# Network operations of VectorE placed anew among the half steps of two interleaved LSTMs

### Which function is being tuned?

```python
def step(carry, xw_t):                       # both layers
    prev_h, prev_c = carry
    i, f, o, g = jnp.split(xw_t + prev_h @ Wh, 4, axis=1)
    next_c = sigmoid(f) * prev_c + sigmoid(i) * tanh(g)
    next_h = sigmoid(o) * jnp.tanh(next_c)
    return (next_h, next_c), next_h

# first network: route each token to 1 of 64 tiles, then a small spline
cluster_gates = _calibrate(xf @ cluster_sigs.T, knot_values, temperature)
cluster_idx = jnp.argmax(cluster_gates, axis=-1)
tile_gates = _calibrate(xf @ sigs.T, knot_values, temperature)
local_idx = jnp.argmax(gates_of_that_cluster, axis=-1)
tile_idx = cluster_idx * TPC + local_idx
h = jax.nn.gelu(xf @ compress_w1 + compress_b1, approximate=False)
comp = jnp.tanh(h @ compress_w2 + compress_b2)
hh = jax.nn.relu(jnp.einsum('ni,nig->ng', comp, spline_w1[tile_idx]) + spline_b1[tile_idx])
mag = jnp.einsum('ng,ngo->no', hh, spline_w2[tile_idx]) + spline_b2[tile_idx]
y = layernorm(xf + mag * directions[tile_idx] * output_scale[0]) * norm_gamma + norm_beta

# second network
s = jnp.einsum('btd,dm->btm', x, Win) + bin_
h = jax.nn.relu(s[..., None] * W1 + b1)      # 16 knots for each of 64 columns
g = jnp.einsum('btmh,mh->btm', h, W2) + b2
out = jnp.einsum('btm,md->btd', g, Wout) + bout

x = x + network0(lstm0(x, cond_1024))
x = x + network1(lstm1(x, cond_1024))
```

### What was edited?

Only the places change, and what they force. The routing of the first network starts one half step earlier and ends in half 7; its two compression sums stand in slot 0 of half 7; the statistics of the norm go to slot 0 of half 10. The eight sums of the second network start in half 10 and end in half 23, which is half 7 of the next round. Its output product goes from half 6 to half 10 and its last sum from (6, 2) to (11, 0), except for the chunk before the last; an input group of the first LSTM goes from half 10 to half 6, and the bias sets of the two LSTMs trade places. The output product gets columns of its own in the bank.

```diff
-ROUTE_AT = [(1, 1), (1, 2), (2, 0), (2, 1), (2, 2), (3, 0), (3, 1), (3, 2), (4, 0), (4, 1), (4, 2), (5, 0), (5, 1), (5, 2),
-            (6, 0), (6, 1), (7, 1)]
-SPLINE_AT = [(8, 1), (8, 2), (9, 0), (9, 1), (10, 1), (11, 1), (12, 1)]
+ROUTE_AT = [(0, 1), (0, 2), (1, 0), (1, 1), (2, 0), (2, 1), (2, 2), (3, 0), (3, 1), (4, 0), (4, 1), (4, 2), (5, 0), (6, 0),
+            (6, 1), (7, 0), (7, 0)]
+SPLINE_AT = [(8, 1), (8, 2), (9, 0), (9, 1), (10, 0), (11, 1), (12, 1)]
 AGGREGATE_AT = (10, 2)
-INNER_AT = [(12, 2), (13, 1), (14, 1), (14, 2), (15, 1), (16, 1), (18, 1), (20, 1)]
-OUT_AT = (6, 2)
-
-FIRST_X_AT, L0_X_AT = [9, 10, 11, 12], [10, 12]
+INNER_AT = [(10, 1), (12, 2), (13, 1), (14, 2), (15, 1), (21, 1), (22, 2), (23, 1)]
+INNER_END_AT = [(10, 1), (12, 2), (13, 1), (14, 2), (15, 1), (18, 1), (20, 1), (21, 1)]
+OUT_AT, OUT_END_AT = (11, 0), (6, 2)
+
+FIRST_X_AT, L0_X_AT = [9, 10, 11, 12], [6, 12]
...
-FFN1_END_AT, FFN1_IN_AT = 6, [8, 9]
+FFN1_END_AT, FFN1_LAST_END_AT, FFN1_IN_AT = 10, 6, [8, 9]
...
-TANHS_AT, GELU_AT, S1_AT = (1, 0), (2, 1), (9, 0)
+TANHS_AT, GELU_AT, S1_AT = (0, 0), (2, 1), (9, 0)
...
-RELU_AT = [(10, 0), (11, 0), (12, 0), (14, 0), (15, 0), (16, 0), (18, 0), (19, 0)]
-
-BIAS0_AT, BIAS1_AT = [(6, 0), (8, 1)], [(4, 0), (5, 0)]
+RELU_AT = [(10, 0), (11, 0), (12, 0), (14, 0), (15, 0), (17, 0), (18, 0), (19, 0)]
+
+BIAS0_AT, BIAS1_AT = [(4, 0), (5, 0)], [(6, 0), (8, 1)]
...
-                if half == FFN1_END_AT and c2.real and c2.n < LAST:
+                if half == (FFN1_LAST_END_AT if c2.n == LAST - 1 else FFN1_END_AT) and c2.real and c2.n < LAST:
 
                     pe.wait_ge(inner_step, c2.count(HALF, HALF))
-                    pe.matmul(ps_d[:, 0:D], inner[:, :], wout2[:, :], start=True, stop=False, skip_group_check=True)
-                    pe.matmul(ps_d[:, 0:D], ones3[:, :], biasb[:, CH:], start=False, stop=True,
+                    if not c2.first:
+                        pe.wait_ge(o_ready, c2.count(1))
+                    if c1.real and c1.n < LAST and half == FFN1_END_AT:
+                        pe.wait_ge(s1_ready, c1.count(1, 1))
+                    pe.matmul(out_ps, ones3[:, :], biasb[:, CH:], start=True, stop=False, skip_group_check=True)
+                    pe.matmul(out_ps, inner[:, :], wout2[:, :], start=False, stop=True,
                               skip_group_check=True).then_inc(ffn1_ps_ready, 1)
...
                     else:
-                        pe.wait_ge(o_ready, c1.count(1))
+                        pe.wait_ge(s1_ready, c1.count(1))
+                    if c1.n > 1:
+                        pe.wait_ge(o_ready, c1.count(1, -1))
```

More of the change, by code:

```diff
@@ L263, in build @@
         ps_d = ps("ps_d", [128, 512])
-        turn_ps, h_tok_ps = ps_b[:, 0:128], ps_c[:, 256:256 + D]
+        turn_ps, h_tok_ps, out_ps = ps_b[:, 0:128], ps_c[:, 256:256 + D], ps_d[:, TOK:TOK + D]
         w_lstm0_x = sem("w_lstm0_x")
@@ L1160, in add_up @@
                     dve.wait_ge(out_stored[r.parity], c2.pairs(16))
-                summed = ps_b if c2.n == LAST else ps_d
-                nc.vector.tensor_tensor(o_tok[r.parity][:, :], summed[:, 0:D], x1_tok[c2.quarter][:, :], ALU.add).then_inc(o_ready, 1)
+                summed = ps_b[:, 0:D] if c2.n == LAST else out_ps
+                nc.vector.tensor_tensor(o_tok[r.parity][:, :], summed, x1_tok[c2.quarter][:, :], ALU.add).then_inc(o_ready, 1)
             def last_knots():
@@ L1198, in fill @@
                 for c, at in ((c1, half), (c2, half + 2 * STEPS)):
-                    for j in steps_at(INNER_AT, at, which):
+                    for j in steps_at(INNER_END_AT if c.n == LAST - 1 else INNER_AT, at, which):
                         if c.real and c.n < LAST:
                             inner_sum(c, j)
-                if (half, which) == OUT_AT and c2.real and c2.n < LAST:
+                if (half, which) == (OUT_END_AT if c2.n == LAST - 1 else OUT_AT) and c2.real and c2.n < LAST:
                     add_up(r, c2)
```

### What did one profiled run look like?

One profiled execution on the slowest core, in us unless ns is written; L12 is line 12 of the kernel. 1 busy time (PEld: TensorE's weight loads), 2 busy tenths in 40 slices (PEclk: granted clock), 3 DMA queues, 4 the chain that ended last, 5 costly groups with the idle time before them and its releaser, 6 DMA issues.

```text
span 324.5 us, 14743 instructions
## 1 busy us (share of the span) xinstructions
PE 284.4 (88%) x5727; PEld 252.4 (78%) x5727; DVE 263.5 (81%) x1681; ACT 206.6 (64%) x855; POOL 93.9 (29%) x371
## 2 busy tenths in 40 slices
PE   5876888999999999999999999999999998867542
PEld 5454677989898989898989898889899897745431
DVE  3658668788898889898989888888989898876484
ACT  3543545477777777776767676777777776654441
POOL 2164422223232323232323232323232323121341
PEclk9999996555555555555555555555555555555555
DMA  4720000000000000000000000000000000000000
GB/s 134 244 68 8 3 0 5 2 4 3 11 3 12 3 10 5 12 2 6 10 2 13 2 11 4 12 2 12 3 11 6 10 3 12 3 9 2 10 2 17
DMA packets 7826, 5.62 MB, mean 17 GB/s; under 512 B 3401, under 2 KB 6732, under 8 KB 7756
## 3 DMA queue, kind: packets, MB, share of 16 engines
q1 hardware_dynamic: 7468, 4.41, 4.8%
q10 hardware_dynamic: 288, 0.27, 0.2%
HBM read 3.62 MB, written 1.05 MB: 14 GB/s over the span
## 4 chain that ended last, share of the span: by engine, by line
PE 53%; DVE 29%; ACT 11%; issue 5%; DMA 1%; POOL 1%; POOLq 0%; DVEq 0%
PE pre L534 32%; PE pre L508 10%; DVE mixed L1014 6%; DVE h_high L1027 5%; DVE gates L1021 5%; ACT gates L776 4%; ACT cell_tanh L780 4%; DVE inner L1118 3%; PE ps_d L631 2%; PE ps_d L561 2%; PE ps_a L549 2%; DVE h_now L1032 2%; PE ps_c L567 2%; PE pre L592 1%; ACT relus L788 1%
## 5 line engine op out<-in xcount | busy, mean ns | idle before, releaser
L534 PEld LDWEIGHTS pre<-h_high,whb 128*128 128x128 bf16 x3048 | 113.7, 107 | 54.7 <-DVE h_high L1027 45.7
L534 PE MATMUL pre<-h_high,whb 128*128 128x16 f16 x3048 | 127.0, 177 | 27.1 <-DVE h_high L1027 24.2
L418 POOL TENSOR_TENSOR h_low<-h_now,h_high 128x16 f16<-128x16 f32 x256 | 58.4, 228 | 216.6 <-DVE h_now L1032 216.6
L534 PE MATMUL pre<-h_low,whb 128*128 128x16 f16 x2032 | 95.9, 176 | 0.6 <-POOL h_low L418 0.6
L780 ACT ACTIVATE cell_tanh<-gates 128x16 f32<-128x16 f32 x256 | 55.2, 216 | 58.0 <-DVE gates L1021 43.0
L776 ACT ACTIVATE gates<-pre 128x64 f32<-128x64 f32 x256 | 56.6, 221 | 44.7 <-PE pre L534 39.7
L508 PE MATMUL pre<-x_t,wx 128*128 128x128 f32 x200 | 74.5, 482 | 3.0 <-ACT pre L756 1.3
L534 PEld LDWEIGHTS pre<-h_low,whb 128*128 128x128 bf16 x2032 | 75.5, 105 | 1.3 <-POOL h_low L418 0.8
L1014 DVE SCALAR_TENSOR_TENSOR mixed<-gates 128x48 f32<-128x48 f32 x256 | 53.0, 207 | 24.5 <-ACT gates L776 19.5
L1027 DVE TENSOR_TENSOR h_high<-mixed,cell_tanh 128x16 f16<-128x16 f32 x256 | 44.7, 174 | 20.6 <-ACT cell_tanh L780 13.2
L788 ACT ACTIVATE relus<-s,kb,kw 128x128 f32<-128x128 f32 x120 | 57.8, 482 | 0.0
(11 more groups left out here) (165 smaller groups left out, 304.0 us busy)
## 6 DMA issues: line engine op xcount, KB each, us to landing
x_beta<-in_x_tokens SPq DMA_DIRECT2D x4, 256.0 KB, 5.1
out_x<-o_tok SPq DMA_DIRECT2D x16, 64.0 KB
x_t<-in_x_turned SPq DMA_DIRECT2D x5, 192.0 KB, 2.9
wh<-in_L_cond_Wh SPq DMA_DIRECT2D x2, 256.0 KB, 3.3
wx<-in_L_cond_Wx ACTq DMA_DIRECT2D x1, 256.0 KB, 3.3
wx<-in_L_cond_Wx SPq DMA_DIRECT2D x1, 256.0 KB, 4.5
x_t<-in_x_turned SPq DMA_DIRECT2D x1, 64.0 KB, 2.9
beta<-in_L_ffn_norm_beta SPq DMA_DIRECT2D x1, 64.0 KB, 3.0
```

The costliest lines, as they stand in the source:

```text
L418: nc.gpsimd.tensor_tensor(h_low[l][p][:, now], h_now[l][:, :], h_high[l][p][:, now], ALU.subtract).then_inc(part_ready[l][1], 1)
L534: mm = pe.matmul(pre[l][p][:, q, s], whb[l][:, wp, g * D:(g + 1) * D], h_part_of(l, was, part, before), start=False, stop=True, skip_group ...
```

### How fast was the old version?

| | before |
|---|---|
| Median of 3 runs | 326.23 us |
| Profiled execution, its own time | 326.31 us |
| Its span in the trace | 324.5 us |
| TensorE products, busy | 284.4 us (88%) |
| VectorE busy | 263.5 us (81%) |
| ScalarE busy | 206.6 us (64%) |
| GpSimd busy | 93.9 us (29%) |
| Chain that ended last | TensorE 53%, VectorE 29%, ScalarE 11%, issue 5% |

### Faster or slower?

New time over old: 1.0023, so close to no change.

The changed kernel takes 326.89 us (median of 18 runs, 326.70 to 327.12), the kernel before in the same runs 326.20 us (325.81 to 326.52). The ratio is 1.0023, with a 95% interval of 1.0016 to 1.0031: slower by 0.69 us, where a gain of 0.8 us had been forecast. The profiled executions are closer together, 326.70 and 326.31 us, with spans of 324.9 and 324.5 us.

What follows compares the result with a forecast made beforehand. No single engine was taken to bound the kernel, but two recurrences, latency loops of about 2.03 us per step. Per round, 0.35 us off less 0.25 added, over some 12 rounds, allowed as 0.8 us: 325.4 us, range 323.3 to 327.9.

Steps and rivals of the forecast that it cites:

- the last one of the sum: Whole kernel: 0.1 us off in some 12 full rounds, 1.2 us at most, allowed as 0.8 us: 325.4 us.
- 0.3 us to get back behind TensorE: Halves 7 and 11: the second recurrence regains 0.3 us lost behind TensorE in half 6, so only about 0.25 passes through.
- the two compression sums: Between mix and cell of half 7: 0.19 us each before overlap, counted as 0.15 us added.
- `picked` behind the state: Behind the state of half 3, it holds the next mix for 0.13 us, which comes off.
- the one-hot product between mix and cell: Half 6: it stands there for 0.26 us, partly hidden by the mix's latency; 0.15 us counted as coming off.
- half 7 belonging to the second LSTM alone: Half 7, like half 11, was assigned to the second recurrence, so of up to 0.45 us added only about 0.25 passes.
- The statistics in half 10: Between mix and cell of half 10: an operation of 0.28 us, counted as 0.1 us added.
- The output sum and the longer TensorE product ahead of half 11: Half 11: output sum (0.28 us) counted as 0.1 added, plus 0.1 for the output product's bias ahead of it.
- gains that meet TensorE's own load: Across the full rounds: allowing for these lowers the gain from 1.2 us at most to 0.8 us.
- The rival: Statistics and output sum head VectorE's stretch to half 15, halves 4 to 6 gain nothing: 0.15 us a round added; slower 0.33.

### Why was the prediction wrong?

**The main cause.** The forecast was 325.4 us, and the measured time 326.89 us against 326.20 before. The step that failed is the last one of the sum, from a gain per round to the time of the kernel: it put nothing for single places at which VectorE pauses, and nothing for the tail, the rounds in which only the second LSTM still runs. By the traces each of the two costs 0.52 us more than before. Inside an undisturbed round the change does gain, 16.77 us instead of 16.83. That is lost again first of all because the change moved VectorE's operations against fixed pauses of that engine. In the trace of the changed kernel, `x_tok` (the first network's output) in round 3, the one-hot product in round 8 and the second network's first inner sum in round 10 start about 0.35 us late for no wait of their own, and each lengthens its round by 0.23 to 0.28 us; before the change this happens once. With 40 idle memsets ahead of VectorE's program, which alter the count of its instructions and not its work, all three are gone, rounds 3 to 14 take 201.35 instead of 202.06 us, and the ratio to the kernel before falls from 1.0023 (1.0016 to 1.0031) to 0.9993 (0.9985 to 1.0002). With 6 memsets it falls to 0.9999 (0.9989 to 1.0008).

What the pauses are is bounded by their places. All seven that were seen in rounds 2 to 15, in three programs (the changed kernel, the kernel before, and the kernel before with 6 idle memsets ahead), are among VectorE's records 191, 319, 447 and so on in the trace, every 128th. The traces also show when instructions are fetched. Section 3 of the page of the changed kernel has two queues for them:

```profile
q8 instruction: 45, 0.74, 1.0%
q14 instruction: 25, 0.20, 0.2%
```

The packets of the second that carry instructions during the work hold 8,192 bytes each, and in all eight traces one of them starts between 2.1 us before and 0.94 us after each of VectorE's records 191, 319, 447 and so on (14 of the queue's 25 packets in each trace, 112 of 112 places in all); it moves with them when memsets are put ahead. For the seven late operations it starts 0.66 to 0.94 us behind the operation. So VectorE crosses from one fetched block to the next at these places, and the late operation doesn't wait for the bytes of that packet, which come after it.

The Trainium skill's page "Runtime: NRT & Kernel Launch" says, in "Instruction fetch mechanics", that an engine's instructions are refilled in blocks of 16 KiB, or 256 instructions, and calls the cost of crossing a block mostly hidden. The trace agrees with a fixed spacing and with "mostly": most of the 128-record places show no late operation. It differs in the size of the block, 8,192 bytes here, which by that page's 256 instructions in 16 KiB is an estimated 128 instructions, and a late start of 0.25 to 0.35 us is not hidden. That the pauses belong to the crossing of a block is shown by their places; what VectorE does in the 0.25 to 0.35 us is not shown. Why only some places show stays open too. All seven operations wait for more than one semaphore (the outputs of ScalarE, GpSimd or TensorE besides their own predecessor). In the changed kernel with 6 memsets ahead, `centred`, which has a single wait, stood at such a place and started 0.09 us after its forerunner. But two waits are not enough: in the kernel before with 6 memsets, `o_tok` of round 16 has them, stands at such a place (record 1727) and follows its forerunner by 0.05 us.

**The tail was left out.** This is the other half of the step that failed. The forecast multiplied a gain per round by some 12 full rounds, and let the second LSTM absorb what is put into halves 7 and 11, since it had 0.3 us to get back behind TensorE. From round 16 on that LSTM is alone and absorbs nothing. There the two compression sums make half 7 take 2.09 us instead of 1.99, and half 11 takes 2.17 and 2.56 us instead of 1.98 and 2.29: the output product of half 10 waits for ScalarE's copy of the other half of its bank, and then stands ahead of the state's products. The timeline of round 16 in the changed kernel:

```profile
288.92 0.37 ACT L838 ACTIVATE s<-ps_d,bin 128x128 f32<-128x128 f32 x1
...
289.43 0.26 PE L636 MATMUL ps_d<-biasb,ones 128*128 128x128 bf16 x1 [0.55 <-ACT s L838]
289.49 0.74 PE L637 MATMUL ps_d<-wout,inner 128*128 128x128 f32 x2
...
290.03 0.52 PE L535 MATMUL pre<-h_high,whb 128*128 128x16 f16 x12
...
291.18 0.28 DVE L1169 TENSOR_TENSOR o_tok<-ps_d,x_tok 128x128 f32<-128x128 f32 x1
291.38 0.16 DVE L1028 SCALAR_TENSOR_TENSOR gates<-mixed 128x16 f32<-128x16 f32 x1
```

In all the tail loses 0.52 us by the trace. With the second network's places of before in the tail the ratio is 1.0011 (1.0002 to 1.0020) instead of 1.0023, and with the 40 memsets besides 0.9984 (0.9975 to 0.9993), where the memsets alone give 0.9993. In each of these pairs the intervals overlap; the tail gets 0.18 and 0.27 us shorter by the traces. With these places 0.3 us of the tail's loss is left, 0.11 us in half 7, where the two compression sums stay, and 0.17 us in half 5, which took 1.99 us before the change and takes 2.16 us with them, behind a low part of 0.38 us on GpSimd. That it goes back to the first network's places, which were not put back, is argued and not shown.

**What held, and what was mis-sized, in a clean round.** The forecast took 0.35 us off a round and let 0.25 us of added work through. The first LSTM's steps get shorter by 0.18 us in half 4 (0.13 was counted for `picked` behind the state) and by 0.13 in half 6 (0.15 for the one-hot product between mix and cell), and longer by 0.13 in half 8, 0.03 in half 10, 0.07 in half 12 and 0.03 in half 14. The second's get shorter by 0.15 in half 7 and by 0.12 in halves 5, 9 and 13 together, and longer by 0.19 in half 11. The round ends 0.06 us shorter instead of 0.1 (16.79 us in the runs with memsets, 0.04 shorter). The term that was mis-sized rests on half 7 belonging to the second LSTM alone: VectorE runs in order, the cell of half 7 comes 0.36 us after its mix instead of 0.24, and the mix of half 8, which is the first LSTM's, follows that cell by the same 0.62 to 0.64 us as before, so it comes later by as much. The statistics in half 10 cost less than the 0.1 us counted. The output sum and the longer TensorE product ahead of half 11 cost the 0.2 us that were counted. In all the clean rounds gain 0.73 us, near the 0.8 of the forecast, but by luck: the forecast had 0.1 us in each of 12 rounds and took 0.4 off for gains that meet TensorE's own load, while the rest went where VectorE's order passed it from one LSTM to the other.

**The rival.** It had the gain of halves 4 to 6 die on TensorE and 0.15 us a round added, 328 us. The side was right and the mechanism not: that gain is there in every clean round, and 328 us is 1.1 us more than was measured.

**The start.** Until round 3 the trace after is 0.17 us behind. Three traces with the same program up to there, the changed kernel and the two with other places in the tail alone, differ by as much (61.60, 61.72 and 61.82 us until half 0 of round 3), so this part is not established.

### What carries over to other kernels?

When a change of 0.1 us a round is measured in an unrolled kernel, compare the rounds one by one before explaining the total: a few rounds that are longer by the same amount at unrelated operations, with "issue" as the only reason, are a matter of where the program's instructions fall, and a handful of idle instructions ahead of it tells such luck from the change. The DMA packets that carry instructions show where such places are. Take a gain per round only for the rounds that have both recurrences, and cost the start and the tail by themselves. In an engine that serves two loops in turn, no place belongs to one loop: what is late in one is in front of the other.

### What did the runs show that was not expected?

- VectorE starts an operation 0.25 to 0.35 us late at single places of its program, always at a record with remainder 63 of 128, and an instruction packet of 8,192 bytes starts within 2.1 us of every such record, late or not. One such start cost a round 0.2 to 0.3 us, and the traces of the two programs differ by 0.5 us through this alone.
- A low part on GpSimd takes 0.22 us in the median where no inner sum of VectorE is running as it starts. Where one was running, it ended 0.07 to 0.08 us behind that sum, in 295 of 296 such places of the eight traces. It then took 0.25 to 0.26 us in most of them, as the sum had begun 0.16 us earlier, and 0.38 to 0.40 us in four where it had begun 0.03 to 0.04 us earlier. The Trainium skill's page "SBUF — State Buffer" says, in "SBUF: two separate sides", of the pair of ports that VectorE and GpSimd share that it is an exclusive lock, for which a VectorE operation with two inputs from SBUF competes with a GpSimd one that reads SBUF; an inner sum is such an operation, so the trace agrees.
- The mean granted clock of TensorE over a run is near 0.53 or near 0.58, whatever the kernel, and it doesn't explain the 0.69 us: of the changed kernel's 18 runs 2 are near 0.53, at 326.85 us on average, and 16 near 0.58, at 326.93. In another set of runs the kernel before took 326.34 us in 7 runs near 0.53 and 326.50 us in 20 near 0.58. The two kinds differ in the first 57 us of the trace; from 60 to 76 us the granted clock is 0.50 in both. The profiled execution of the kernel before is of the second kind (0.578) and that of the changed kernel of the first (0.535), so the two traces may differ by some 0.1 us through this.
